# A two-layer fusion kernel: the second scoring pass of its head attention as 64-column tiles without the masked quarter

## Chip, cores and metric

One core of one Trainium2 chip. The metric is the device time of one execution in microseconds (us).

## What is computed

The reference takes 32 images and 32 texts. Each image gives 4 tokens (a patch projection with GELU), which are put ahead of the text's 128, so that each of the 32 sequences has 132 tokens of 64 features. A single-head attention follows (layer norm, softmax over all tokens, residual), and then a block of 4 heads of 16 features, each with 4 experts' queries, whose core is cut to this:

```python
q = einsum('bnsd,neod->bneso', sx, wq)      # 4 heads n, 4 query sets e
k = einsum('bnsd,nod->bnso', sx, wk)
causal = where(tril(ones((s, s), bool)), 0.0, -inf)
scores = einsum('bnesd,bntd->bnest', q, k) * d ** 0.5 + causal
att = softmax(scores, axis=-1)
qkv = einsum('bnest,bntd->bnesd', att, v)
```

A gate mixes the four query sets, then come a layer norm, a small feed-forward stage per head, another norm, head gates and the residual. A key later than the query is masked; the change concerns these scores.

## The kernel before

The kernel is written with explicit semaphores and one hand-written order of instructions per engine. Its first third computes the tokens and the first attention for all 32 sequences. The second part (from about 90 us) runs a software pipeline: step s = 0 to 41 handles sequence s and the neighbours of s in other stages. The order of the work on TensorE is the function `step_b` at L1790; the other engines have a `step_b` of their own.

In this part the first 128 of 132 tokens of a sequence are the main ones, held in a permuted order (`MAIN`); the other 4 are handled as tails, two sequences together. Queries and keys are split into three bf16 parts, and six products of parts are stacked as 96 rows (16 features each), so that one bf16 matmul over 96 rows gives nearly fp32 scores. The DMA queue of SyncE builds these stacks (`qstack`, `kstack`), four of each in turn.

- Pass 1 (`pass1`, L1645): scores with queries on the partitions, to find each row's maximum. A mask matmul (L1659, identity times mask) and then the scores (L1663), in banks 0 and 1. VectorE reduces them (L1210, `row_max`) and splits the maxima into three bf16 parts (`split_max`, L1223); `turn_max` (L1681) turns them, ScalarE copies them (L863), and a DMA puts them as rows 96 to 98 under the stacked queries.
- Pass 2 (`pass2`, L1667): scores with keys on the partitions, one head n at a time, in bank 2 or 3. L1676 writes the mask for all 128 keys by 512 columns (identity times `mask_cols`, start=True), L1677 adds the scores less the maxima (99 rows). The 512 columns are ordered (2 groups, low or high half of the queries, 64 queries x 2). ScalarE takes the exponential of the whole bank (L869) into `pT`. The head waits for the exponential of two heads before (`s_ex`), head 0 also for the DMA of the maxima.
- `weigh_b` (L1690): values times exponentials, four tiles of 32 columns in fp32, one per head. VectorE masks them (L1230), `turn_out` (L1702) turns them into rows of 84 per query set.
- `project` (L1542, L1543): queries and keys of sequence s + 2. `project_values` (L1631, and L1635 in odd steps): values.
- Tails: `tail_turn` (L1725, L1727), `tail_weigh` (L1734, L1739) in odd steps, `tail_scores` (L1713 in odd steps, L1719 in all). L1713 waits for VectorE's `mask_tail` (L1240).
- The feed-forward stage for three sequences at a time: L1757 (transposes), L1765, L1770, L1776. Each step from 8 on has one of L1757, L1770 or L1776 behind head 3.

In one step TensorE does: pass 1 for s (two of three banks), `weigh_b` for s - 2, pass 1's third bank, `project`, `tail_turn`, pass 2 for s - 1 heads 0 and 1, `tail_weigh`, `turn_out`, `turn_max`, `project_values`, head 2, `tail_scores`, head 3, one part of the feed-forward stage. "Odd step" below means a step with odd s.

`LH` is 64 and `MAIN` 128. `NE` and `NH` are 4.

Of the kernel before, what the change touches and what calls it, by code (L numbers as in the profile page):

```python
# [25 lines left out]
NH, NE, HD = 4, 4, 16  # L26
# [4 lines left out]
MAIN = 128  # L31
# [9 lines left out]
STACKS = 4  # L41
# [10 lines left out]
LH = MAIN // 2  # L52
# [97 lines left out]
def fusion_kernel(nc, x, txt, tokw, ca, c128, c64, fc2, masks, out, dbg=None):  # L150
    ctx = ExitStack()
    with ctx:
        def sb(name, shape, dt=F32):
            return ctx.enter_context(nc.sbuf_tensor(name, shape, dt))

        def sem(name):
            return ctx.enter_context(nc.semaphore(name))
# [41 lines left out]
        ident_bf = masks_sb[:, 0:P]  # L199
        mask_rows = masks_sb[:, P:P + NE * P]  # L200
        mask_cols = masks_sb[:, P + NE * P:P + 2 * NE * P]
# [71 lines left out]
        qstack = [sb(f"qstack{i}", [ROWS + PARTS, NH, QCOLS], BF16) for i in range(STACKS)]  # L273
        kstack = [sb(f"kstack{i}", [ROWS + PARTS, NH, S], BF16) for i in range(STACKS)]
# [136 lines left out]
        s_p2 = sem("s_p2")  # L411
# [66 lines left out]
        def rounds(b):  # L478
            return b // STACKS + 1
# [951 lines left out]
        def _(pe):  # L1431
# [7 lines left out]
            for i in range(PW2):  # L1439
                mm = pe.matmul(banks[7][0:D, 0:P], tokw_sb[:, i, :], xs2[:, :, 2 * i:2 * i + STEP * (NTOK - 1) + 1:STEP],  # L1440
                               start=(i == 0), stop=(i == PW2 - 1))
# [203 lines left out]
            def pass1(b, k):  # L1645
# [18 lines left out]
                                   kstack[b % STACKS][0:ROWS, n, 0:keys], start=False, stop=(a == blocks[-1]))  # L1664
                mm.then_inc(s_p1, 1)

            def pass2(b, n):  # L1667
                p = b % BUFS
                if n == 0:
                    pe.wait_ge(m_in[b % STACKS], 16 * rounds(b))  # L1670
                if b * NH + n > 1:
                    pe.wait_ge(s_ex, b * NH + n - 1)
                elif n == 1:
                    pe.wait_ge(s_tsplit, M4.at(0, "rest"))
                bank = banks[2 + n % 2]
                pe.matmul(bank[:, :], ident_bf, mask_cols, start=True, stop=False)  # L1676
                pe.matmul(bank[:, :], kstack[b % STACKS][:, n, 0:MAIN], qstack[b % STACKS][:, n, :], start=False, stop=True).then_inc(s_p2, 1)  # L1677

            def turn_max(b):
                pe.wait_ge(s_m, M4.at(b, "low"))  # L1680
# [109 lines left out]
            def step_b(s):  # L1790
# [15 lines left out]
                if 0 <= s - 1 < B:  # L1806
                    pass2(s - 1, 0)
                    pass2(s - 1, 1)
# [12 lines left out]
                if 0 <= s - 1 < B:  # L1821
                    pass2(s - 1, 2)
# [111 lines left out]
```

## Time and profile before

| what | us |
|---|---|
| median of 3 runs (lowest, highest) | 443.08 (440.1, 444.99) |
| the profiled execution | 444.5 |
| its span in the profile | 442.7 |

```text
span 442.7 us, 8668 instructions
## 1 busy us (share of the span) xinstructions
PE 365.2 (82%) x2876; PEld 219.3 (50%) x2876; DVE 296.3 (67%) x800; ACT 197.9 (45%) x529; POOL 157.4 (36%) x211
## 2 busy tenths in 40 slices
PE   1678998685979889999799998999988999886441
PEld 1556776562545445565454564554545545434110
DVE  4836876252635826877758879488795887956733
ACT  1333675313544534465435464364553655452110
POOL 4520324216222140244333333352523525143253
PEclk9868999657997968999979999699998999996555
DMA  9510001216222222222222222122222222100000
GB/s 184 145 67 2 2 1 37 61 39 103 51 67 66 73 69 65 72 63 57 54 50 62 60 66 56 45 59 55 64 59 58 56 61 58 26 11 10 0 9 18
DMA packets 59626, 23.94 MB, mean 54 GB/s; under 512 B 33182, under 2 KB 58974, under 8 KB 59582
## 3 DMA queue, kind: packets, MB, share of 16 engines
q1 hardware_dynamic: 56304, 19.92, 19.4%
q10 hardware_dynamic: 2654, 2.39, 2.0%
q0 software_dynamic: 624, 1.08, 1.1%
q8 instruction: 23, 0.38, 0.4%
q14 instruction: 21, 0.17, 0.1%
HBM read 4.39 MB, written 1.08 MB: 12 GB/s over the span
## 5 line engine op out<-in xcount | busy, mean ns | idle before, releaser
L1210 DVE TENSOR_REDUCE mx<-bank 128x4 f32<-128x512 f32 (+1 forms) x96 | 64.2, 684 | 46.1 <-PE bank L1663 46.1
L869 ACT ACTIVATE o_flat<-bank 128x512 f32<-128x512 f32 x128 | 74.2, 588 | 26.6 <-PE bank L1677 25.6
L592 POOL TENSOR_TENSOR parts<-rest,parts 128x388 bf16<-128x388 f32 x32 | 30.0, 938 | 120.2 <-ACT parts L795 120.1
L1676 PE MATMUL bank<-masks_sb 128*128 128x512 bf16 x128 | 50.5, 394 | 8.7 <-DMA qstack<-mpartsT 7.4
L627 POOL TENSOR_TENSOR arena<-arena,half_neg 128x12 f32<-128x12 f32 x22 | 50.5, 2293 | 1.7
L1677 PE MATMUL bank<-qstack,kstack 99*128 99x512 bf16 x128 | 50.4, 394 | 0.0
L1659 PE MATMUL bank<-masks_sb 128*128 128x512 bf16 x96 | 41.1, 428 | 7.7 <-DVE mx L1210 6.7
L791 ACT ACTIVATE parts<-bank 128x388 bf16<-128x388 f32 x32 | 15.8, 493 | 67.6 <-PE bank L1543 67.6
L1663 PEld LDWEIGHTS bank<-kstack,qstack 96*128 96x128 bf16 x512 | 34.3, 106 | 15.8 <-issue 6.1
L1663 PE MATMUL bank<-kstack,qstack 96*128 96x128 bf16 (+1 forms) x512 | 41.9, 219 | 0.0
L1690 PE MATMUL bank<-o_flat,va 128*32 128x512 f32 x256 | 38.0, 669 | 0.4 <-ACT o_flat L869 0.4
L1702 PE MATMUL bank<-k,o_flat 128*128 128x84 f32 x256 | 37.4, 291 | 0.2
L1702 PEld LDWEIGHTS bank<-k,o_flat 128*128 128x128 f32 x256 | 34.6, 202 | 4.3 <-DVE o_flat L1230 2.1
L1659 PEld LDWEIGHTS bank<-masks_sb 128*128 128x128 bf16 x96 | 9.9, 103 | 42.9 <-DVE mx L1210 28.6
L1230 DVE TENSOR_TENSOR o_flat<-bank,nz 128x512 f32<-128x512 f32 x32 | 21.9, 686 | 12.4 <-PE bank L1690 6.6
L1542 PE MATMUL bank<-sxT,k 128*128 128x128 f32 x128 | 22.4, 300 | 2.1 <-DVE rest L1133 1.3
L795 ACT ACTIVATE parts<-rest 128x388 bf16<-128x388 f32 x32 | 16.7, 523 | 15.8 <-DVE rest L1133 15.2
L1676 PEld LDWEIGHTS bank<-masks_sb 128*128 128x128 bf16 x128 | 13.5, 106 | 19.4 <-DMA qstack<-mpartsT 8.7
L636 POOL TENSOR_TENSOR arena<-arena,k 128x192 f32<-128x192 f32 x11 | 7.7, 697 | 37.1 <-DVE arena L1368 37.1
L619 POOL TENSOR_SCALAR nz<-sxT 128x128 f32<-128x128 f32 x32 | 20.7, 648 | 0.0
L1542 PEld LDWEIGHTS bank<-sxT,k 128*128 128x128 f32 x128 | 17.8, 200 | 3.8 <-ACT arena L908 2.1
L1133 DVE TENSOR_TENSOR rest<-bank,parts 128x388 f32<-128x388 f32 x32 | 17.8, 556 | 0.8 <-ACT parts L791 0.3
(247 smaller groups left out, 706.1 us busy)
## 6 DMA issues: line engine op xcount, KB each, us to landing
qstack<-parts SPq DMA_DIRECT2D x192, 64.0 KB, 2.4
kstack<-parts SPq DMA_DIRECT2D x192, 16.5 KB, 1.9
arena<-in_txt SPq DMA_DIRECT2D x4, 256.0 KB, 9.6
h1c<-arena SPq DMA_DIRECT2D x8, 124.0 KB
out<-arena SPq DMA_DIRECT2D x10, 96.0 KB, 2.0
k<-in_c ACTq DMA_DIRECT2D x1, 712.5 KB
arena<-in_masks ACTq DMA_DIRECT2D x1, 646.0 KB, 5.5
tstack<-tparts POOLq DMA_DIRECT2D x6, 96.0 KB, 3.9
```

The costliest lines, as they stand in the source:

```text
L592: pool.tensor_tensor(parts[b % BUFS][:, 2, :], rest[:], parts[b % BUFS][:, 1, :], ALU.subtract).then_inc(s_low, 1)
L627: pool.tensor_tensor(rs, eps, half_neg[:], ALU.pow).then_inc(done, 1)
L869: act.activation(pT[:, n, :], banks[2 + n % 2][:, :], ACT.Exp).then_inc(s_ex, 1)
L1210: dve.tensor_reduce(dst, banks[k % 2][:, :].rearrange("p (a t) -> p a t", t=keys), axis=AX, op=ALU.max).then_inc(s_p1_free, 1)
L1230: dve.tensor_tensor(u_sb.rearrange("p (h t o) -> p h t o", h=NE // 2, o=2), banks[4][:, :].rearrange("p (h t o) -> p h t o", h=NE // 2, o= ...
L1542: pe.matmul(proj_bank(b)[:, j:HALF:NE // 2], c("wq")[:, j * P:(j + 1) * P], sxT[:, cols], start=True, stop=True)
L1659: pe.matmul(bank[:, :], ident_bf, mask, start=True, stop=False)
L1663: mm = pe.matmul(bank[:, i * keys:(i + 1) * keys], qstack[b % STACKS][0:ROWS, n, cols], kstack[b % STACKS][0:ROWS, n, 0:keys], start=False ...
L1676: pe.matmul(bank[:, :], ident_bf, mask_cols, start=True, stop=False)
L1677: pe.matmul(bank[:, :], kstack[b % STACKS][:, n, 0:MAIN], qstack[b % STACKS][:, n, :], start=False, stop=True).then_inc(s_p2, 1)
L1690: mm = pe.matmul(banks[4][HP * n:HP * (n + 1), :], va[b % BUFS][:, n, :], pT[:, n, :], start=True, stop=True)
L1702: mm = pe.matmul(banks[4][:, e * OC:(e + 1) * OC], src, c("wo")[:, e * OC:(e + 1) * OC], start=True, stop=True)
```

## The change

Only `pass2` changes. The bank is seen as four quarters: keys 0 to 63 (`lo`) or 64 to 127 (`hi`), by low (0) or high (1) half of the queries, each quarter 64 partitions x 256 columns. In quarter (hi, 0) every key is masked: it is written with the mask once per bank, by the first head that uses each of the two banks, and nothing writes it later. Quarters (lo, 0) and (hi, 1) get a mask matmul of 64 x 64 (identity) and a score matmul of 99 rows x 64 columns. In quarter (lo, 1) nothing is masked: it gets a score matmul alone. Each of the five matmuls moves 256 columns. The semaphore rises after the last one, as before. The exponential still reads the whole bank.

```diff
--- before.py
+++ after.py
@@ -1664,6 +1664,9 @@
                                    kstack[b % STACKS][0:ROWS, n, 0:keys], start=False, stop=(a == blocks[-1]))
                 mm.then_inc(s_p1, 1)
 
+            def halves(v):
+                return v.rearrange("p (f h c) -> p f h c", f=NE // 2, h=2)
+
             def pass2(b, n):
                 p = b % BUFS
                 if n == 0:
@@ -1673,8 +1676,16 @@
                 elif n == 1:
                     pe.wait_ge(s_tsplit, M4.at(0, "rest"))
                 bank = banks[2 + n % 2]
-                pe.matmul(bank[:, :], ident_bf, mask_cols, start=True, stop=False)
-                pe.matmul(bank[:, :], kstack[b % STACKS][:, n, 0:MAIN], qstack[b % STACKS][:, n, :], start=False, stop=True).then_inc(s_p2, 1)
+                keys, queries = kstack[b % STACKS][:, n, 0:MAIN], halves(qstack[b % STACKS][:, n, :])
+                out_, mask = halves(bank[:, :]), halves(mask_cols)
+                lo, hi = slice(0, LH), slice(LH, MAIN)
+                if b * NH + n < 2:
+                    pe.matmul(out_[hi, :, 0], ident_bf[hi, hi], mask[hi, :, 0], start=True, stop=True)
+                pe.matmul(out_[lo, :, 0], ident_bf[lo, lo], mask[lo, :, 0], start=True, stop=False)
+                pe.matmul(out_[hi, :, 1], ident_bf[hi, hi], mask[hi, :, 1], start=True, stop=False)
+                pe.matmul(out_[lo, :, 0], keys[:, lo], queries[:, :, 0], start=False, stop=True)
+                pe.matmul(out_[hi, :, 1], keys[:, hi], queries[:, :, 1], start=False, stop=True)
+                pe.matmul(out_[lo, :, 1], keys[:, lo], queries[:, :, 1], start=True, stop=True).then_inc(s_p2, 1)
 
             def turn_max(b):
                 pe.wait_ge(s_m, M4.at(b, "low"))
```

## Rows read from the trace of the kernel before

**Rows 1.** The page, part 1: busy time and share of the span of each engine
```profile
PE 365.2 (82%) x2876; PEld 219.3 (50%) x2876; DVE 296.3 (67%) x800; ACT 197.9 (45%) x529; POOL 157.4 (36%) x211
```

**Rows 2.** Waits of PE, 100 to 400 us: total, times, longest
```profile
PE bank L1676 <- DMA qstack<-mpartsT: 7.4, 5, 2.7
PE bank L1659 <- DVE mx L1210: 6.5, 7, 1.6
```

**Rows 3.** Timeline of PE (start, duration, both us), an even and an odd step
```profile
187.59 0.39 PE L1543 MATMUL bank<-sxT,k 128*128 128x132 f32 x2
187.82 0.38 PE L1676 MATMUL bank<-masks_sb 128*128 128x512 bf16 x1
...
188.69 1.06 PE L1702 MATMUL bank<-k,o_flat 128*128 128x84 f32 x8
...
189.89 0.43 PE L1631 MATMUL bank<-k,sxT 128*128 128x64 f32 x2
...
190.69 0.24 PE L1719 MATMUL bank<-kstack,tstack 96*32 96x132 bf16 x4
...
195.89 0.27 PE L1727 MATMUL bank<-kA,pt_end 128*8 128x128 f32 x1
196.00 0.38 PE L1676 MATMUL bank<-masks_sb 128*128 128x512 bf16 x1
...
196.65 0.38 PE L1677 MATMUL bank<-qstack,kstack 99*128 99x512 bf16 x1
196.96 0.26 PE L1734 MATMUL bank<-ptT,va_t 8*32 8x32 f32 x8
197.15 0.32 PE L1739 MATMUL bank<-ptT,va 128*32 128x16 f32 x16
```

**Rows 4.** Timeline of PE, heads 2 and 3 of an odd step
```profile
182.54 0.39 PE L1676 MATMUL bank<-masks_sb 128*128 128x512 bf16 x1
...
182.99 0.22 PE L1713 MATMUL bank<-masks_sb 128*128 128x132 bf16 x1
183.14 0.24 PE L1719 MATMUL bank<-kstack,tstack 96*32 96x132 bf16 x4
183.31 0.39 PE L1676 MATMUL bank<-masks_sb 128*128 128x512 bf16 x1
...
183.85 0.86 PE L1770 MATMUL bank<-arena,fc_sb 65*64 65x384 f32 x2
```

**Rows 5.** Lines L1719, L1770, L1690: durations in ns, min/median/max
```profile
L1719 PE MATMUL bank<-kstack,tstack x128: 231/232/293, 107.4 to 394.1; 96*32 96x132 bf16 x128
...
L1770 PE MATMUL bank<-arena,fc_sb x22: 486/537/902, 183.9 to 429.2; 65*64 65x384 f32 x22
...
L1690 PE MATMUL bank<-o_flat,va x256: 592/617/1063, 110.3 to 396.1; 128*32 128x512 f32 x128
```

**Rows 6.** Timeline of PE, head 3 of an even step
```profile
191.24 0.39 PE L1676 MATMUL bank<-masks_sb 128*128 128x512 bf16 x1 [0.31 <-ACT o_flat L869]
...
191.78 0.89 PE L1776 MATMUL bank<-w,arena 64*128 64x80 f32 x6
```

**Rows 7.** Timeline of PE, its waits (in brackets, us) in six steps, and the next
```profile
213.06 0.39 PE L1659 MATMUL bank<-masks_sb 128*128 128x512 bf16 x1 [1.59 <-DVE mx L1210]
...
219.44 0.23 PE L1713 MATMUL bank<-masks_sb 128*128 128x132 bf16 x1 [1.13 <-DVE u_tail L1240]
...
243.85 0.39 PE L1659 MATMUL bank<-masks_sb 128*128 128x512 bf16 x1 [0.35 <-DVE mx L1210]
...
247.52 0.24 PE L1681 MATMUL bank<-masks_sb,mparts 128*48 128x128 bf16 x1 [0.26 <-DVE mparts L1223]
...
270.86 0.39 PE L1659 MATMUL bank<-masks_sb 128*128 128x512 bf16 x1 [1.60 <-DVE mx L1210]
```

**Rows 8.** Stretches: length, busy us of PE, PEld, DVE, ACT, POOL, clock, DMA
```profile
220.37:227.20 6.83, 6.83 (x38) 4.01 (x38) 2.92 (x5) 1.19 (x3) 2.21 (x2) 0.50 0.27 66
...
240.00:260.00 20.00, 19.05 (x177) 10.84 (x180) 17.26 (x43) 10.95 (x30) 9.50 (x11) 1.00 0.26 62
```

## The prediction

> **What bounds the kernel now.** I read the page first, then the PE's waits, then the PE's timeline step by step. The page shows PE as the busiest engine, 82% of the span [rows 1], and in a dense stretch of 20 us it is busy 19.05 us where VectorE has 17.26 [rows 8]. The waits show that from 100 us on PE is held little: its two largest causes are 7.4 us on the DMA of the maxima and 6.5 us on VectorE's row maxima [rows 2]. So in most steps PE sets the pace, and what is added to its stream moves the end, unless a wait of PE stands behind it.
>
> The timeline is read by starts, because ends are modelled and overlap. Two patterns matter. Where one whole-array matmul follows another, the next starts 0.16 us before the modelled end of the last: L1543's end is 187.59 + 0.39 = 187.98, and L1676 starts at 187.82 [rows 3]. Where the size of the tile changes, it starts only 0.07 us before that end: L1677 ends at 196.65 + 0.38 = 197.03, and L1734 starts at 196.96; L1719 (32-column tiles) ends at 183.14 + 0.24 = 183.38, and the whole-array L1676 starts at 183.31. L1734 (8 rows by 32 columns) to L1739 (128 rows by 32 columns) has it too: 196.96 + 0.26 = 197.22 against 197.15 [rows 3, 4]. So the change of the row size alone costs it. A switch is 0.09 us of empty array, and behind it the first weight load is exposed. The transposes do not switch: L1727 has 8 columns, and L1676 starts 0.16 us before its end [rows 3].
>
> **The change, part by part.** Before, one head of pass 2 streams 512 columns for the mask and 512 for the scores. From a chain of L1676 and L1677 a 512-column matmul is 0.217 us start to start (four of them lie between 187.82 and 188.69) [rows 3], so a head is 0.43 us.
>
> Removed: these 1024 columns. Added: five matmuls of 256 columns, each 0.107 us by half of 0.217. They are of two sizes: the mask tiles 64 x 64, the score tiles 99 rows x 64 columns. The two mask tiles lie in different rows and columns of the array, the first two score tiles in different columns. L1719 shows what tiles in different columns do: four of them take 0.24 us together where one takes 0.232 [rows 4, 5]. I take both couples as concurrent, so the streaming is 3 x 0.107 = 0.32 us in place of 0.43, a gain of 0.11 us per head and 14 us for 128 heads.
>
> Against it stand the switches, two per head: into the mask's size and into the scores' size. The exposed load of 64 bf16 columns is in no row; it is between L1719's 0.01 (its 0.232 us against 0.22 for L1713, 32 bf16 columns) and L1770's 0.05 (537 against 486 ns at its minimum, 64 fp32 columns) [rows 4, 5]. L1690's 32 fp32 columns expose 617 - 592 = 25 ns, and fp32 is loaded twice, so I take 0.025; the ends give 4 us less and 6 us more over 256 loads. Then the mask part is 0.025 + 0.107 + 0.005 for the second tile + 0.09 = 0.23 us, and the score part 0.025 + 0.107 + 0.107 + 0.09 = 0.335 us. (The third score matmul loads its weights behind the running ones, as L1690's later loads do; I cost that at nothing. If it were exposed it would be another 3 us.) A head is 0.57 us where it is followed by a switch.
>
> The sum goes by stretch, with starts from rows 3, 4 and 6:
> - Heads 0 and 1, odd step. L1727 ends 196.16, entry at 196.09, two heads of 0.57 end at 197.23, where L1734 began at 196.96 after its own switch: +0.27.
> - Heads 0 and 1, even step. L1543 ends 187.98, entry at 187.91, then 189.05 in place of 188.69: +0.36; L1702's first load is now exposed, about 0.06 (L1770's excess): +0.42.
> - Head 2, odd: from 182.54 to 183.11 in place of 182.99 for L1713, +0.01 for its load: +0.13. Even: L1631 ends 190.32, entry 190.25, 190.82 in place of 190.69: +0.13.
> - Head 3 enters through L1719's old switch. Before L1770, which has the scores' own tile size, the last switch and its load vanish: 0.47 in place of 0.54, less 0.05: -0.12. Before L1776 (already a switch; 191.24 to 191.78): +0.03. Before whole-array work (L1757, or pass 1 in steps that have no feed-forward stage): +0.13 to +0.15. The three take turns: +0.02 on average, and +0.13 in the first seven.
>
> An odd step gains 0.42 us, an even one 0.57. Over 32 steps: 16 x 0.42 + 16 x 0.57 + 0.8 = 16.6 us of PE time. The two extra mask matmuls at the start are 0.2 us at most and stand in the first step, where PE waits on DMAs anyway [rows 2].
>
> **What of it is hidden.** Behind the added time stand waits of PE that it does not itself release. In six steps of the steady part they are: L1659 for VectorE 1.59 us, L1713 for VectorE 1.13, L1659 0.35, L1681 0.26 and L1676 for ScalarE 0.31 [rows 6, 7]. The pattern recurs: L1659's 1.59 us at 213.06 is 1.60 again at 270.86, 57.8 us later [rows 7]. Each can take in only what was added since the engine it waits for last waited on PE, a step or less: about 0.5, 0.40 (heads 0 to 2 of an odd step), 0.35, 0.26 and 0.29. That is 1.8 us of the 3.0 that six steps add. From 177 us on there are 3.8 such spans: 6.8 us. In the early part the waits for the maxima's DMA (7.4 us over 5 times [rows 2]) (the timeline has four of the five before 160 us) lie behind heads 2 and 3 of the step before and take 0.25 each, some: 1.2 us. Hidden: 8.0 us. The bounds are nothing hidden (+16.6) and everything that the waits hold (another 5, +3.6 in all).
>
> ScalarE's exponentials wait for each head; before, PE even came 0.31 us too early for them at 191.24 [rows 6], and now the heads come slower, so I expect no new wait there.
>
> Sum: the profiled execution took 444.5 us. 444.5 + 16.6 - 8.0 = 453.1. The median of the three runs is 1.4 us lower, so on its scale it is 451.7; I say **452 us**, 2% slower. A measurement of this kernel tells about 1% from no change.
>
> A rule of the Trainium skill points the other way: TensorEngine Tiling (Array Packing), Overview, promises up to 2x where a dimension is at most 64. By it alone a head would be about 0.32 us and the kernel 14 us faster, near 429. Rows 3 and 4 show why I do not take it: each change of size leaves 0.09 us empty, and this code changes size twice per head.
>
> **Rivals.**
> 1. *All of it lands, and the clock falls more often (461 to 476, chance 0.20).* The granted clock falls to the lower level, 1.2 GHz, after thin stretches: from 220.37 to 227.20 it was 0.50, right after L1713's wait of 1.13 us [rows 7, 8]. More empty array makes stretches thinner. A spell of 6.83 us can cost up to half of itself, 3.4 us. With little hidden (461) and up to four more spells: 475. Against it: the stretch from 240 to 260 has old switches and the waits of 0.35, 0.26 and 0.31 us, and stayed at 1.00 [rows 8].
> 2. *The two mask tiles do not run together (467, chance 0.07).* They lie in different rows and write to one bank; no row of this trace has that. If the second waits for the first, each head streams 0.107 us more: 128 x 0.107 = 14 us on top of 453. The same page of the Trainium skill, Restrictions and Gotchas, says that different row tiles cannot access the same PSUM bank simultaneously; that would be this case. I leave it low because these two write different partitions, and the code issues them back to back.
> 3. *The other side: size changes with the same column width are free (440, chance 0.10).* If only a change of column width drains the array, then 64 x 64 to 99 x 64 costs nothing, and each group of heads has one entry and one exit. Then even steps: 187.91 + 0.025 + 6 x 0.107 + 0.09 = 188.67 against 188.69; odd steps: 196.85 against 196.96, head 3 about -0.13 on average. Some -0.155 per step, -5 us over 32: 439.5, and a bit more where it only lengthens waits, so 440. It decides if both inner switches (0.11 us each with the load) go away. Against it speaks L1734 to L1739, which keep 32 columns and change rows and show the full gap.
> 4. *The waits take in nearly all, or the spells of low clock end because L1713's wait shrinks (445, chance 0.08).* If VectorE really sets the heavy steps, nearly all of the waits' time would serve as cover: 444.5 + 3.6 less the scale's 1.4 gives 446.7, and one spell fewer gives 444.
>
> **How the numbers follow.** The forecast itself (446 to 461) has 0.55. For the range I leave out the far part of rival 1 and most of rival 3: 443 to 473. Slower by over 1% (above 447.5): nearly all of the forecast, 0.50, and rivals 1 and 2, 0.27: 0.77. Within 1%: 0.05 of the forecast, 0.07 of rival 4, 0.04 of rival 3: 0.16. Faster: 0.06 of rival 3 and 0.01 of rival 4: 0.07.
>
> **What would show it.** In the timeline of the changed kernel a head in a dense stretch should take 0.57 us from first mask tile to the next head's first, with some 0.23 us to the first score tile. The two mask tiles and the first two score tiles should start within 0.01 us of each other, the third score tile 0.11 to 0.13 us later. L1713's wait should fall from 1.13 to about 0.7 us, L1681's 0.26 should vanish. The six-step pattern should grow from 57.8 to about 59 us. If a head takes 0.45 us or less, the inner switches are free and rival 3 holds; if it takes 0.68, rival 2. If the head is as forecast but the end is beyond 461, rival 1 holds, and the granted clock must show it. The forecast is also wrong if the heads are as said and the pattern of six steps stays at 58 us (rival 4).

## The result, and the profile after

The changed kernel took 453.4 us (median of 4 runs, 450.3 to 456.6) against 444.0 for the kernel before on the same chip: a ratio of 1.022, with a 95% interval of 1.011 to 1.033. In a second measurement (12 runs, run e4 below) the medians were 451.9 and 445.6, a ratio of 1.014. The comparison leaves out runs over 1.5% above the fastest of a kernel, and its ratio there was 1.006 (1.002 to 1.011); since those left out are mostly those with a lower mean clock, which is a part of what this change does, I give the medians of all runs beside it. By these medians the change is slower by 6 to 9 us; by the comparison's second ratio it is 0.6%, or 3 us. The forecast was 452.

The page of the changed kernel, part 1:

```profile
PE 384.1 (84%) x3262; PEld 231.0 (51%) x3262; DVE 295.1 (65%) x800; ACT 202.7 (45%) x529; POOL 157.5 (35%) x211
```

PE is busy 384 us in place of 365 [rows 1], though pass 2 streams 768 columns per head, one after another, in place of 1024. Both figures hold time at the lower clock, in which the same matmuls are busy for longer. (Line numbers behind `pass2` are 11 higher: L1690 is L1701, L1702 is L1713, L1713 is L1724, L1719 is L1730, L1681 is L1692.)

The timeline of PE in an odd step (start, duration):

```profile
180.18 0.27 PE L1738 MATMUL bank<-kA,pt_end 128*8 128x128 f32 x1
180.38 0.29 PE L1684 MATMUL bank<-masks_sb 64*64 64x256 bf16 x1
180.38 0.29 PE L1685 MATMUL bank<-masks_sb 64*64 64x256 bf16 x1
180.61 0.30 PE L1686 MATMUL bank<-qstack,kstack 99*64 99x256 bf16 x1
180.61 0.30 PE L1687 MATMUL bank<-qstack,kstack 99*64 99x256 bf16 x1
180.74 0.27 PE L1688 MATMUL bank<-qstack,kstack 99*64 99x256 bf16 x1
180.94 0.29 PE L1684 MATMUL bank<-masks_sb 64*64 64x256 bf16 x1
...
184.69 0.29 PE L1684 MATMUL bank<-masks_sb 64*64 64x256 bf16 x1
...
185.16 0.81 PE L1781 MATMUL bank<-arena,fc_sb 65*64 65x384 f32 x2
```

L1684 and L1685 are the two mask tiles, L1686 to L1688 the three score tiles. A head is read from L1684 to the next L1684: 180.94 - 180.38 = 0.56 us, in place of 0.43. The two mask tiles start together, the score tiles 0.23 us after them, also together, the third score tile 0.13 us later, and 0.20 us behind it the next head begins. Each change of tile size starts 0.07 us before the modelled end of what is ahead of it: 180.18 + 0.27 = 180.45 against 180.38, 180.38 + 0.29 = 180.67 against 180.61, 180.74 + 0.27 = 181.01 against 180.94. Before L1781, which has the size of the score tiles, head 3 takes only 0.47 us.

The even step:

```profile
188.85 0.39 PE L1543 MATMUL bank<-sxT,k 128*128 128x132 f32 x2
189.17 0.29 PE L1684 MATMUL bank<-masks_sb 64*64 64x256 bf16 x1
...
190.29 1.17 PE L1713 MATMUL bank<-k,o_flat 128*128 128x84 f32 x8
```

Where heads 0 and 1 took 187.82 to 188.69 [rows 3], they now begin 0.32 us behind L1543's start (0.23 before) and last 1.12 us, and L1713 takes 1.17 us in place of 1.06.

What PE waits for, 100 to 410 us (total, times, longest):

```profile
PE bank L1659 <- DVE mx L1210: 4.3, 4, 1.1
...
PE bank L1684 <- DMA qstack<-mpartsT: 3.4, 3, 1.6
PE bank L1724 <- DVE u_tail L1240: 2.8, 4, 0.8
```

The wait for the row maxima fell from 6.5 to 4.3 us, that for the maxima's DMA from 7.4 to 3.4 [rows 2], and L1681's wait for VectorE [rows 7] is in the list no more. Its two waits in the heavy step, 1.59 and 1.13 us [rows 7], are now:

```profile
215.03 0.39 PE L1659 MATMUL bank<-masks_sb 128*128 128x512 bf16 x1 [1.12 <-DVE mx L1210]
...
221.40 0.23 PE L1724 MATMUL bank<-masks_sb 128*128 128x132 bf16 x1 [0.84 <-DVE u_tail L1240]
```

Six steps are read from one turned maximum to the sixth after it (L1681, now L1692). In the kernel before, they take 274.76 - 216.97 = 57.8 us:

```profile
216.97 0.24 PE L1681 MATMUL bank<-masks_sb,mparts 128*48 128x128 bf16 x1
229.32 0.24 PE L1681 MATMUL bank<-masks_sb,mparts 128*48 128x128 bf16 x1
...
274.76 0.24 PE L1681 MATMUL bank<-masks_sb,mparts 128*48 128x128 bf16 x1
```

In the changed kernel:

```profile
219.19 0.24 PE L1692 MATMUL bank<-masks_sb,mparts 128*48 128x128 bf16 x1
...
250.07 0.24 PE L1692 MATMUL bank<-masks_sb,mparts 128*48 128x128 bf16 x1
260.73 0.24 PE L1692 MATMUL bank<-masks_sb,mparts 128*48 128x128 bf16 x1
...
279.72 0.24 PE L1692 MATMUL bank<-masks_sb,mparts 128*48 128x128 bf16 x1
...
309.08 0.24 PE L1692 MATMUL bank<-masks_sb,mparts 128*48 128x128 bf16 x1
318.14 0.24 PE L1692 MATMUL bank<-masks_sb,mparts 128*48 128x128 bf16 x1
...
337.12 0.24 PE L1692 MATMUL bank<-masks_sb,mparts 128*48 128x128 bf16 x1
```

60.5 us, and then 57.4: the same six steps of the pattern, three microseconds apart. One and the same step takes 10.66 us (250.07 to 260.73) and then 9.06 (309.08 to 318.14). The stretches at the lower clock, called spells here, differ. By windows (length, busy us of PE, PEld, DVE, ACT, POOL, granted clock):

```profile
222.35:229.18 6.83, 6.83 (x38) 4.00 (x38) 2.89 (x5) 1.19 (x3) 2.19 (x2) 0.51 0.23 55
253.07:256.48 3.41, 3.41 (x22) 1.17 (x21) 1.38 (x2) 0.75 (x4) 3.01 (x3) 0.51 0.17 41
```

The heavy step is the one with the two long waits. The spell behind it is there as before [rows 8], and there is a second one at 253 in a step where the kernel before had none.

The trace shows one more difference, behind the last turned maximum (387.31 in the kernel before, 394.29 in the changed one):

```profile
387.31 0.24 PE L1681 MATMUL bank<-masks_sb,mparts 128*48 128x128 bf16 x1 [0.26 <-DVE mparts L1223]
```

```profile
394.29 0.24 PE L1692 MATMUL bank<-masks_sb,mparts 128*48 128x128 bf16 x1
```

From there to the end of the span it is 442.7 - 387.31 = 55.4 us before and 454.8 - 394.29 = 60.5 us now. Windows over the last dense work of PE, first the kernel before, then the changed one:

```profile
387.31:401.31 14.00, 12.00 (x97) 5.86 (x97) 8.60 (x31) 7.68 (x20) 6.42 (x7) 1.00 0.04 10
```

```profile
396.39:410.04 13.65, 13.65 (x64) 5.69 (x62) 4.00 (x13) 5.10 (x11) 4.73 (x4) 0.50 0.03 8
```

The kernel before did this work at full clock; in the changed kernel a spell of 13.65 us fell on it. So the time had two suspects: the work added on PE, and the clock.

### The profile page after: what moved, and what is told of

Same layout as the page of the kernel before. It is cut to its first block and busy times, and to the rows that moved or that the text cites. A ratio compares the mean times of both kernels' runs of the same rounds, so it can differ in the third digit from the quotient of the medians.

```text
span 454.8 us, 9440 instructions
## 1 busy us (share of the span) xinstructions
PE 384.1 (84%) x3262; PEld 231.0 (51%) x3262; DVE 295.1 (65%) x800; ACT 202.7 (45%) x529; POOL 157.5 (35%) x211
## 5 line engine op out<-in xcount | busy, mean ns | idle before, releaser
L869 ACT ACTIVATE o_flat<-bank 128x512 f32<-128x512 f32 x128 | 75.5, 594 | 31.1 <-PE bank L1688 28.8
L1659 PE MATMUL bank<-masks_sb 128*128 128x512 bf16 x96 | 41.3, 430 | 6.2 <-DVE mx L1210 4.8
L1701 PE MATMUL bank<-o_flat,va 128*32 128x512 f32 x256 | 42.3, 740 | 0.0
L1684 PE MATMUL bank<-masks_sb 64*64 64x256 bf16 x128 | 38.7, 302 | 3.9 <-DMA qstack<-mpartsT 3.4
L1687 PE MATMUL bank<-qstack,kstack 99*64 99x256 bf16 x128 | 39.3, 307 | 0.0
L1686 PE MATMUL bank<-qstack,kstack 99*64 99x256 bf16 x128 | 39.3, 307 | 0.0
L1713 PE MATMUL bank<-k,o_flat 128*128 128x84 f32 x256 | 39.2, 299 | 0.0
L1685 PE MATMUL bank<-masks_sb 64*64 64x256 bf16 x128 | 38.6, 302 | 0.0
L1688 PE MATMUL bank<-qstack,kstack 99*64 99x256 bf16 x128 | 36.5, 285 | 0.0
L1713 PEld LDWEIGHTS bank<-k,o_flat 128*128 128x128 f32 x256 | 34.1, 204 | 3.8 <-issue 2.8
L1659 PEld LDWEIGHTS bank<-masks_sb 128*128 128x128 bf16 x96 | 9.8, 102 | 43.1 <-DVE mx L1210 24.8
L1684 PEld LDWEIGHTS bank<-masks_sb 64*64 64x64 bf16 x128 | 13.4, 104 | 23.1 <-issue 11.2
L1686 PEld LDWEIGHTS bank<-qstack,kstack 99*64 99x64 bf16 x128 | 13.8, 108 | 16.6 <-issue 2.6
```

What stands on the lines that cost most here:

```text
L869: act.activation(pT[:, n, :], banks[2 + n % 2][:, :], ACT.Exp).then_inc(s_ex, 1)
L1659: pe.matmul(bank[:, :], ident_bf, mask, start=True, stop=False)
L1684: pe.matmul(out_[lo, :, 0], ident_bf[lo, lo], mask[lo, :, 0], start=True, stop=False)
L1685: pe.matmul(out_[hi, :, 1], ident_bf[hi, hi], mask[hi, :, 1], start=True, stop=False)
L1686: pe.matmul(out_[lo, :, 0], keys[:, lo], queries[:, :, 0], start=False, stop=True)
L1687: pe.matmul(out_[hi, :, 1], keys[:, hi], queries[:, :, 1], start=False, stop=True)
```

## The experiments

All times are medians of all runs of a kernel. With each stands the median of the granted clock, since it turned out to matter, and the ratio of the comparison where there is one.

| run | us | kernel before, same chip | clock, its / before's | ratio of the comparison |
|---|---|---|---|---|
| e1_one_size | 448.7 | 445.6 | 0.863 / 0.882 | 1.004 |
| e2_switches | 445.0 | 445.6 | 0.912 / 0.882 | 1.005 |
| e3_pad256 | 441.1 | 445.6 | 0.909 / 0.882 | 0.991 |
| e4_as_changed | 451.9 | 445.6 | 0.871 / 0.882 | 1.006 |
| e5_before_filled | 437.8 | 444.0 | 0.903 / 0.882 | none |
| e6_changed_filled | 445.2 | 444.0 | 0.894 / 0.882 | none |
| e7_one_size_filled | 440.7 | 444.0 | 0.886 / 0.882 | none |
| e8_balanced_filled | 441.5 | 446.0 | 0.889 / 0.876 | 0.995 |
| e9_one_size_filled_again | 444.4 | 446.0 | 0.889 / 0.876 | 1.004 |
| e10_before_filled_again | 437.4 | 446.0 | 0.908 / 0.876 | 0.991 |

**e4, the changed kernel again.**

> The changed kernel as it is, for a tighter ratio on the same chip as the others. Theory: 452 to 455 us, 1.02 of the kernel before. If it comes under 447 or over 460, the first measurement was off and the sum has to be looked at again.

451.9 against 445.6 us, by medians 1.014: at the lower edge of what was expected for the time, under it for the ratio. Its trace has the long stretch at the end too: 60.5 us behind the last turned maximum, in a spell from 395.8 on. In the ten traces of the other kernels this stretch takes 55.4 to 56.0 us.

**e1, one tile size.**

```diff
-pe.matmul(out_[lo, :, 0], ident_bf[lo, lo], mask[lo, :, 0], start=True, stop=False)
-pe.matmul(out_[hi, :, 1], ident_bf[hi, hi], mask[hi, :, 1], start=True, stop=False)
+pe.matmul(out_[lo, :, 0], ident_bf[:, lo], mask[:, :, 0], start=True, stop=False)
+pe.matmul(out_[hi, :, 1], ident_bf[:, hi], mask[:, :, 1], start=True, stop=False)
```

> The two mask tiles take all 128 rows in place of 64, so that all five matmuls of a head have one tile size (128 rows x 64 columns). Same columns, same tiles, same number of instructions as the changed kernel; only the switch inside each head is gone, and the one between heads 0 and 1. Theory (a change of tile size costs 0.09 us of empty array and an exposed load): a head takes about 0.33 us start to start in place of 0.565, and the kernel comes to 438 to 443 us, 1% or so under the kernel before. Rival (64-column tiles themselves are dear, by more instructions and loads, whatever their rows): a head stays near 0.55 us and the time near 453.

Head 2 of an even step in its timeline:

```profile
188.88 0.43 PE L1631 MATMUL bank<-k,sxT 128*128 128x64 f32 x2
189.24 0.30 PE L1684 MATMUL bank<-masks_sb 128*64 128x256 bf16 x1
189.25 0.30 PE L1685 MATMUL bank<-masks_sb 128*64 128x256 bf16 x1
189.38 0.27 PE L1686 MATMUL bank<-qstack,kstack 99*64 99x256 bf16 x1
189.38 0.27 PE L1687 MATMUL bank<-qstack,kstack 99*64 99x256 bf16 x1
189.49 0.27 PE L1688 MATMUL bank<-qstack,kstack 99*64 99x256 bf16 x1
189.69 0.24 PE L1730 MATMUL bank<-kstack,tstack 96*32 96x132 bf16 x4
```

The scores now follow the masks after 0.13 us in place of 0.23, and the whole head with its way out takes 0.45 us in place of 0.56. It gains nothing against whole-array heads, though: from L1631 to the tail scores it is 189.69 - 188.88 = 0.81 us, where it was 190.69 - 189.89 = 0.80 [rows 3], since the way in is a switch too. Heads 0 and 1 of this step begin 0.36 us apart, where the expectation had 0.33. Same tiles, same number of instructions: the row size alone makes the inner switch, 0.10 us. The rival that 64-column tiles are dear in themselves is out. But the time did not follow, and the expectation missed: 448.7 us, 3 above the kernel before and not 3 to 7 below (by the comparison 0.4% above). PE's two largest waits from 180 to 390 us tell a part of where the gain went:

```profile
PE bank L1659 <- DVE mx L1210: 8.5, 7, 1.7
PE bank L1724 <- DVE u_tail L1240: 4.3, 4, 1.3
```

All waits of PE in this stretch sum to 18.3 us, against 13.6 in the kernel before: PE is busy 190.6 us of this stretch in place of 195.4, and what it saves it then waits for VectorE and the DMA. The trace is of the fastest of this kernel's runs, 444.0 us at a clock of 0.880, with the same spells behind the heavy steps as the kernel before. The median run had a clock of 0.863; where its spells lay no trace shows.

**e2, switches without fewer columns.**

```diff
-pe.matmul(bank[:, :], ident_bf, mask_cols, start=True, stop=False)
+for half in (slice(0, LH), slice(LH, MAIN)):
+    pe.matmul(bank[half, :], ident_bf[:, half], mask_cols, start=True, stop=False)
```

> The kernel before, whose mask matmul is split into two 64-column tiles of 512 columns each, which run together; the scores stay one whole-array matmul. The array streams as many columns as before, and each head has a switch into and out of the 64-column size. Theory: 0.13 us more per head for load, second tile and the way out, and 0.09 us more for the way in where none was (5 heads in two steps): 0.745 us per step, 23.8 us for 32, of which waits of PE take in 8 to 11: 457 to 461 us. Rival (the loss of the changed kernel comes from its five small matmuls and not from switches): 444 to 447 us.

445.0 us, so by the time alone the rival is right. The timeline says otherwise:

```profile
188.47 0.41 PE L1677 MATMUL bank<-masks_sb 128*64 128x512 bf16 x2
188.81 0.39 PE L1678 MATMUL bank<-qstack,kstack 99*128 99x512 bf16 x1
189.13 0.24 PE L1720 MATMUL bank<-kstack,tstack 96*32 96x132 bf16 x4
```

The scores come 0.34 us after the masks in place of 0.22: the switch costs what it should. The added time is there and the total did not grow. This kernel's clock was 0.912, far above the 0.882 of the kernel before: from 180 to 390 us its trace has one spell of 3.4 us, where the kernel before has 17 us of them.

**e3, more columns without switches.**

```diff
+pe.matmul(bank[:, 0:HALF], ident_bf, mask_cols[:, 0:HALF], start=True, stop=True)
 pe.matmul(bank[:, :], ident_bf, mask_cols, start=True, stop=False)
```

> The kernel before with one more mask matmul of 256 columns ahead of each head (whole array, no switch; the mask matmul behind it writes over what it wrote): 128 x 0.108 = 13.9 us of PE time and nothing else, to see how much added PE time reaches the end. Theory (waits of PE take in about half): 449 to 452 us. Rival (PE sets the pace everywhere, and the changed kernel's 9 us are a smaller cost than I worked out): 457 to 458. Rival (VectorE and the DMAs set the pace, and the changed kernel lost by its clock): 444 to 446.

All three missed: 441.1 us, 1% faster than the kernel before (ratio 0.991, 0.987 to 0.994), with 13.9 us (128 x 0.108) more work on PE, which is the busiest engine. The window of the steady part shows where the time came back, first the kernel before, then this one:

```profile
180.00:390.00 210.00, 195.41 (x1682) 110.73 (x1680) 166.76 (x449) 108.39 (x298) 80.85 (x98) 0.96 0.23 57
```

```profile
180.00:390.00 210.00, 198.70 (x1788) 116.55 (x1787) 165.82 (x449) 111.54 (x299) 82.42 (x98) 1.00 0.24 57
```

In this run no spell of 1.2 GHz is left in this part. From here on the theory had two terms, time on PE and spells, and the next runs were built to part them.

**e5, e6, e7: fill the two waits of the heavy step.** The same edit in the kernel before, in the changed kernel (3 and 2 in place of 4 and 3), and in e1's kernel:

```diff
+def heavy(s):
+    return s % 6 == 1 and 7 <= s < B
+def fill(i, n):
+    for _ in range(n):
+        pe.matmul(banks[i][:, :], ident_bf, mask_cols, start=True, stop=True)
 ...
 c_part(s, 4, c_first)
+if heavy(s):
+    fill(2, 4)
 if 0 < s < B:
     pass1(s, 2)
 ...
+if heavy(s):
+    pe.wait_ge(s_ex, (s - 1) * NH + 2)
+    fill(3, 3)
 if 0 <= s - 1 < B:
     tail_scores(s - 1)
```

> The kernel before; in every sixth step from 7 on (7, 13, 19, 25, 31), TensorE writes the mask four times (512 columns each, 0.87 us) into bank 2 ahead of pass 1's third bank, where it waits 1.59 us, and three times into bank 3 ahead of the tail scores, where it waits 1.13 us. Nothing of it is read; the work stands inside waits. Theory (what the waits cost is less themselves than the spells of 1.2 GHz that follow): the spells near 220, 278 and 336 us go, such a step takes about 9.3 us in place of 12.4, and the kernel 434 to 440 us. Rival (the spells have another cause, and the faster time of the run with 256 more columns per head is something else): the spells stay and the time is 444 to 448.

> The changed kernel with the same filling, three times 512 columns and two times (its waits are shorter: 1.1 and 0.8 us). The masked quarter of banks 2 and 3 is written with the same mask, so it stays. Theory (of the changed kernel's 6 to 9 us a part is clock): if the spells go, 441 to 446 us; it then still stands 4 to 8 us above the filled kernel before, which is the switches' own price less what is hidden. Rival (all of the loss is clock): it comes level with the filled kernel before. Rival (all of it is switches): it stays at 451 to 454.

> The changed kernel with one tile size (masks over 128 rows) and the filling of four and three. Theory (one size saves 5 us of TensorE time, which the clock took back in the unfilled run): 430 to 437 us, below both kernels and below the filled kernel before by 2 to 5 us. Rival (one size saves nothing that reaches the end, since VectorE sets the pace where TensorE gets faster): level with the filled kernel before within 1 us.

e5 came to 437.8 us (before: 444.0), and again to 437.4 (before: 446.0) in run e10. Its heavy step, in the timeline:

```profile
218.85 0.82 PE L1684 MATMUL bank<-masks_sb 128*128 128x512 bf16 x3
220.04 0.23 PE L1720 MATMUL bank<-masks_sb 128*128 128x132 bf16 x1 [0.37 <-DVE u_tail L1240]
```

L1720 (L1713 before) does not start sooner for it: 220.04 - 217.57 = 2.47 us behind the turned maximum, as in the kernel before (219.44 - 216.97). But the steps behind it run at full clock:

```profile
180.00:390.00 210.00, 199.03 (x1719) 109.95 (x1718) 167.37 (x454) 111.26 (x303) 83.88 (x99) 1.00 0.23 56
```

```profile
217.57 0.24 PE L1688 MATMUL bank<-masks_sb,mparts 128*48 128x128 bf16 x1
226.78 0.24 PE L1688 MATMUL bank<-masks_sb,mparts 128*48 128x128 bf16 x1
...
272.22 0.24 PE L1688 MATMUL bank<-masks_sb,mparts 128*48 128x128 bf16 x1
...
326.87 0.24 PE L1688 MATMUL bank<-masks_sb,mparts 128*48 128x128 bf16 x1
```

The step from one turned maximum to the next, across the heavy step, takes 9.21 us; the kernel before took 12.36 there (216.97 to 229.32). Six steps take 54.65 us in place of 57.8. A spell of 6.8 us thus costs 3.1 us. The spells near 220, 278 and 336 us are gone, here and in e10. The theory holds for them, and its rival is out: nothing but useless work inside the waits was added, with a wait of PE for ScalarE ahead of the second part. The kernel before reaches such a time now and then by itself: two of its eleven runs beside e5 took 436.0 and 437.1 us. What the filling changes is how often.

The filled changed kernel (L1699 is its turned maximum) took 445.2 us; six of its steps without a spell are

```profile
274.58 0.24 PE L1699 MATMUL bank<-masks_sb,mparts 128*48 128x128 bf16 x1
...
330.38 0.24 PE L1699 MATMUL bank<-masks_sb,mparts 128*48 128x128 bf16 x1
```

55.80 us, against 54.65 in e5. That is the change's own price at full clock: 1.15 us in six steps. Two spells of 3.4 us were left in other steps, each of which took 10.6 us in place of 9.06. The two spans are 441.9 and 435.9 us; of the 6.0 us between them some 3.1 are these two spells (2 x 1.55), and 2.9 are left for PE. The medians are 7.5 us apart and would leave 4.4, if the median runs had the same two spells, which no trace shows. So PE's own share is some 3 to 4.5 us. Both rivals, all clock and all switches, are out.

e7 took 440.7 us: above e5, not below it by 2 to 5. One size saves time on PE, and it does not reach the end: six steps without a spell take 54.54 us in e7's trace (311.43 to 365.97) and 54.55 in e9's (217.68 to 272.23), against e5's 54.65. The rival has this right, but the kernel was not level with e5 either. In its trace six other steps without a spell take 56.10 us (217.66 to 273.76), with 1.48 us of waiting for the maxima's DMA at 253.03 in them. And from the first turned maximum to the ninth it took 76.6 us in place of 73.7, with 27 us at the lower clock in place of 19.

**e8, e9, e10: both halves of the array streaming.**

```diff
-if b * NH + n < 2:
-    pe.matmul(out_[hi, :, 0], ident_bf[hi, hi], mask[hi, :, 0], start=True, stop=True)
-pe.matmul(out_[hi, :, 1], ident_bf[:, hi], mask[:, :, 1], start=True, stop=False)
+pe.matmul(bank[hi, :], ident_bf[:, hi], mask_cols, start=True, stop=False)
```

> The filled one-size kernel, in which the right-hand mask tile writes all 512 columns for keys 64 to 127 every time (so the masked quarter is written anew and not kept). It runs beside the left-hand tiles, so a head should take the same 0.33 us, with both halves of the array streaming all of the time in place of the left one alone in the last third. Theory A (the clock falls with how much of the array streams): fewer spells of 1.2 GHz than in the filled one-size kernel, and 435 to 439 us. Theory B (it falls with the time in which nothing streams, which is the same): as many spells and level within 1.5 us, 439 to 442.

> The filled one-size kernel again, on the same chip as the other two: 439 to 442 us, 2 to 4 us above the filled kernel before. If it comes level with that or below, its first measurement was the chip's.

> The filled kernel before again, to hold its gain against a second set of runs: 436 to 440 us, 1.0 to 1.8% below the kernel before.

441.5 and 444.4 us, with the same clock of 0.889; the runs of e8 reach from 437.0 to 448.2, those of e9 from 440.4 to 448.1. 441.5 is in theory B's range, but e9 lies 2.9 us above it and not within 1.5, and the equal clocks do not support theory A. From 180 us to the last turned maximum the trace of e8 has one spell of 3.4 us, and so has that of e7, while e9, which is e7's kernel, has one of 13.7 and one of 3.4. Two runs of one kernel differ by more than the two kernels do. This one is inconclusive. e9 came above its expectation (444.4, not 439 to 442), but 7 us above the filled kernel before on the same chip: one size with fewer columns is no gain here, filled or not.

## Why the prediction was right, and where it was not

**The heads: right.** 0.57 us forecast, 0.56 measured; the parts too (0.23 to the first score tile, 0.13 to the third, 0.47 before the feed-forward matmul of the same size). In an even step L1702 pays 0.11 us behind a switch, not 0.06. Heads 0 and 1 add a little less than forecast there: from L1543 to L1702 it is 1.44 us in place of 1.10, which is 0.34 and not 0.36. So the step was put 0.03 too low.

**The concurrency, rival 2: out.** The mask tiles, in different rows and in one bank, start together. By the Trainium skill's rule on row tiles and banks (TensorEngine Tiling (Array Packing), Restrictions and Gotchas) the second could have been held; in this case, with different partitions of the bank, it was not.

**The free inner switch, rival 3: out,** by the timeline of the changed kernel, and by e1, which removes that switch and nothing else: 0.10 us per head.

**What the waits hide: right in the steady part, too low in the early one.** I put 3.0 us of added PE time in six steps against 1.8 hidden, so 1.2 left. The filled pair, which has no spells in those steps, shows 1.15. Where neither a spell nor a wait for the maxima's DMA falls in six steps, their length repeats to 0.02 us within a trace, and between e5 and e10, so they can be laid side by side:

| run | six steps at full clock, us | more than e5 | PE time added in them |
|---|---|---|---|
| e5, e10 (before, filled) | 54.65 | | |
| e3 (256 more columns per head) | 55.63 | 0.98 | 24 x 0.108 = 2.6 |
| e6 (changed, filled) | 55.80 | 1.15 | 3.0, as forecast |
| e2 (switches alone) | 56.24 | 1.59 | 6 x 0.745 = 4.5, as forecast |

In all three, the end of six steps moves by a bit over a third of what was added. L1713's wait fell to 0.84 (forecast: about 0.7), L1681's vanished. In the early part I allowed 1.2 us for the waits on the maxima's DMA; they fell by 4.0 us (7.4 to 3.4), and in the filled pair from 10.3 to 3.8. So the term "Hidden: 8.0 us" was too small, and the 8.6 us that I laid on PE alone too large: the filled pair leaves 3 to 4.5.

**The clock: the step that failed.** The forecast itself had no term for it, and rival 1 had it as an extra on top of the full 16.6 us. In fact it was a part of the middle case: the changed kernel has spells in places where the kernel before has none (253 us), one of 3.4 us costing about 1.6 us. That is why "the six-step pattern should grow to about 59" came out as 60.5 and 57.4: the first six steps hold 10.2 us of spells and the second 3.4, and at 0.46 us per us of spell (3.15 of 6.83) both come down to 55.8, the length that e6 shows at full clock.

The profiled pair can be split at the turned maxima. The first one comes at the same time in both, 95.8 us.

| stretch | before, us | changed, us | difference | at the lower clock, before and changed |
|---|---|---|---|---|
| first to ninth turned maximum | 76.8 | 74.9 | -1.9 | 25.6, 20.5 |
| ninth to last | 214.8 | 223.6 | +8.8 | 17.1, 27.3 |
| last to the end | 55.4 | 60.5 | +5.1 | 41.4, 55.0 |

In the second row the 10.2 us more at the lower clock are worth some 4.7 (an estimate at the same 0.46), which leaves 4.1 for PE, as 1.15 in six steps does over 23 steps (4.4). In the third row nearly everything is the spell on the last dense work, which the changed kernel has in both of its traces; e6, where none falls there, takes 55.8 us. In the first row the change costs next to nothing, 5 us less at the lower clock counted in; the forecast had 4.0 us there (16.6 less 3.8 x 3.0, less 1.2). So of the 12.1 us between these two executions PE's own share is about 4 to 4.5, and the rest is the clock. The profiled execution of the changed kernel was its slowest, 456.6 us, so the medians hold less of the clock.

PE's share was too high and the clock's missing, and the total, 6 to 9 us, came out as forecast in part by luck, because the two misses cancel. How many spells fall in a run varies, and with it the time: the 12 runs of e4 reach from 444.9 us (clock 0.901) to 456.4 (0.850). What makes a spell begin at 253 us in the changed kernel the runs do not settle (e8 and e9 did not tell the two readings apart). In the step that begins at 309.08, PE's work starts at the same times as in the one from 250.07, 59.01 us later, up to the place where the spell fell, and there no spell came. That the spell costs 1.6 us is shown; why spells fall more often with this change is open, and so is why one falls on the last dense work.

**Rivals 1 and 4.** The end did not come beyond 461, so rival 1 is out as it was put, with nothing hidden; its clock was real. Rival 4 is out by the six steps and by the total.

**Twice the speed for small tiles** (the Trainium skill, TensorEngine Tiling (Array Packing), Overview): the streaming of a head falls from 0.43 to 0.32 us by count (three matmuls of 0.107), and in e1, without the inner switch, two heads begin 0.36 us apart. But rows 3 and 4 were the better guide. With the switches the head takes 0.56 us.

**The version that beats both** is the kernel before with its two waits filled: 437.8 and 437.4 us, by medians 1.4% and 1.9% under the kernel before; the comparison's ratio for the second is 0.991 (0.987 to 0.995), so the gain is between 0.9% and 1.9%.

## What to carry to other kernels

Count the changes of tile size, in rows as well as in columns, before counting the columns saved: each cost 0.09 us of empty array and an exposed load here, as much as 256 columns. Where tiles of two sizes alternate, make the small operand as tall as the others (e1), which costs no column; here it took 3 to 4.5 us off the changed kernel's medians (e1 against e4, e7 against e6) and still gained nothing on the kernel before. And where spells of the lower clock come and go, compare a recurring stretch at full clock as well as the totals: in this kernel less work on TensorE was slower (e1), and useless work inside a wait faster (e5, e10).

## What was not expected

Adding 13.9 us of streaming to the busiest engine made the kernel 1% faster (e3), and seven matmuls that nobody reads in five of 32 steps made it 1.4 to 1.9% faster (e5, e10). Filling waits of 1.59 and 1.13 us, which shortens neither by itself, took 3.1 us from the 12.4 between one turned maximum and the next. The kernel whose TensorE has the least to do (e1) had the lowest median clock of all, 0.863. And 5 of the 12 us between the two profiled executions lie behind the last sequence's maxima, where only six changed heads are left: a spell fell there.
